# A receptance gate folded into a logarithm, and a new order of work in the chunk steps

### What is the reference?

```python
h = layernorm(x) * (1 + ca) + sa
k, v = Wk @ mix(h, time_mix_k), Wv @ mix(h, time_mix_v)
sr = sigmoid(Wr @ mix(h, time_mix_r))          # receptance
wkv = scan over t:  y = (e1*a + e2*v) / (e1*b + e2)
x = x + ga * (Wo @ (sr * wkv))
h = layernorm(x) * (1 + cb) + sb
logits = h @ gate_w.T
m, sel = top_k(logits, 2)                      # per choice n:
mask_n = (m_n - logits) / max(|logits|, m_n) > 0.02
weight_n = softmax(logits where not mask_n)[sel_n]   # the second without the first choice
x = x + gb * sum_n weight_n * expert[sel_n](h)  # silu(h@w1.T) * (h@w3.T) @ w2.T
```

### What does the change do?

The argument of the sigmoid is shifted instead of split by sign: ScalarE makes `rtop = relu(r + 33)` and `rexp = exp(33 - rtop)`, which is `exp(-r)` with a bound, VectorE still multiplies `1 + rexp` onto the denominator, `gfac = exp(-14 - ln(den * exp(-14)))` then follows from ScalarE alone, and `garg` falls away. The mean of denominator and numerator becomes two operations, the numerator's behind `den`. The two inverse standard deviations of a step share one `Ln` and one `Exp`; `norm2` stands between the two scans; `place` stands ahead of `decay_args`; the logits are copied after `yT`. On ScalarE the second modulation stands ahead of `negate_high`. On TensorE a step begins with keys, receptance and residual, the ranks go to the bank `pBack`, and the transposes back wait for the ranks to be read. In the routing `dif` takes the place of `eq`, and `mag` and the wide `dif` are gone.

```diff
 # TensorE, step(c)
                 if has1:
                     proj_k(c + 1, nxt)
+                    proj_r(c + 1, nxt)
...
+                if is0:
+                    pe.wait_ge(S("wog_ready"), 1)
+                else:
+                    pe.wait_ge(S("x1_ready"), c)
+                pe.matmul(pAttn[:], ident[:], xs[:, bass.ds(c * TILES, TILES), :], start=True, stop=False)
                 if not is0:
                     pe.wait_ge(S("xn2_ready"), c)
...
-                    if not (isinstance(c, int) and c == 1):
+                    if r is not None:
+                        pe.wait_ge(S("ranks_read"), r + 1)
+                    elif not (isinstance(c, int) and c == 1):
                         pe.wait_ge(S("rows_ready"), c - 1)
...
-                pe.matmul(pAttn[:], ident[:], xs[:, bass.ds(c * TILES, TILES), :], start=True, stop=False)
...
                 m.then_inc(S("attn_ready"), 1)
-                if has1:
-                    proj_r(c + 1, nxt)
 # ScalarE, step(c)
-                if has2:
-                    std1(c + 2)
-                if not is0:
-                    act.wait_ge(S("moments2_ready"), c)
-                    act.activation(xs[:, bass.ds((c - 1) * TILES, TILES), :], til(pAttn[:]), ACT.Copy)\
-                        .then_inc(S("x1_ready"), 1)
-                    std2(c - 1)
                 if has:
                     factors(c, buf, 1)
+                    act.wait_ge(S("r_ready"), c + 1)
+                    act.activation(rtop[:], pR[:], ACT.Relu, bias=rfloor[:, 0:1]).then_inc(S("rtop_ready"), 1)
+                if has2 or not is0:
+                    inv_std(c + 3, c + 2 if has2 else None, None if is0 else c - 1)
+                if not is0:
+                    take_x1(c - 1)
+                if has:
+                    act.wait_ge(S("rtop_ready"), c + 1)
+                    act.activation(rexp[:], rtop[:], ACT.Exp, scale=-1.0, bias=rfloor[:, 0:1]).then_inc(S("rexp_ready"), 1)
...
-                    act.activation(rabs[:], pR[:], ACT.Abs).then_inc(S("rabs_ready"), 1)
-                    act.wait_ge(S("rabs_ready"), c + 1)
-                    act.activation(rexp[:], rabs[:], ACT.Exp, scale=-1.0).then_inc(S("rexp_ready"), 1)
                 r = round_of(c, step.loop, odd)
+                if not is0:
+                    modulate2(c - 1)
                 if not isinstance(c, int):
                     negate_high(c)
-                if not is0:
-                    modulate2(c - 1)
...
-                    act.activation(lden[:], mean[:, 0, :], ACT.Ln).then_inc(S("lden_ready"), 1)
-                    act.wait_ge(S("garg_ready"), c + 1)
-                    act.activation(gfac[:], garg[:], ACT.Exp).then_inc(S("gfac_ready"), 1)
+                    act.activation(lden[:], mean[:, 0, :], ACT.Ln, scale=math.exp(-LOGSHIFT)).then_inc(S("lden_ready"), 1)
+                    act.wait_ge(S("lden_ready"), c + 1)
+                    act.activation(gfac[:], lden[:], ACT.Exp, scale=-1.0, bias=logshift[:, 0:1]).then_inc(S("gfac_ready"), 1)
 # VectorE: states, means, route, step
                 dve.tensor_tensor_scan(state[:, 0, 1:], f1, f2, 0.0, ALU.mult, ALU.add)
-                go()
+                norms()                              # shift1(c + 2), norm2(c - 1, go), go()
...
+                dve.wait_ge(S("states_ready"), c + 1)
+                dve.tensor_tensor(mean[:, 0, :], odds, state[:, 0, 0:CHUNK], ALU.add)\
+                    .then_inc(S("mean_ready"), 1)
+                go()
                 dve.tensor_tensor(ov, odds, pV[:], ALU.mult).then_inc(S("vprods_ready"), 1)
-                go(2)
-                dve.tensor_tensor(mean, state[:, :, 0:CHUNK], fac[:, buf, 2:4, :], ALU.add).then_inc(S("mean_ready"), 1)
...
+                dve.tensor_tensor(mean[:, 1, :], state[:, 1, 0:CHUNK], ov, ALU.add).then_inc(S("num_ready"), 1)
...
-                    m = dve.tensor_tensor(eq[:, g, w, :], logit, bc(best, 2, E), ALU.is_equal)
+                    m = dve.tensor_tensor(dif[:, g, w, :], logit, bc(best, 2, E), ALU.subtract)
-                    m = dve.tensor_tensor(pri, eq[:, g, w, :], bc(prio[:], 1, n), ALU.mult)
+                    m = dve.scalar_tensor_tensor(pri, dif[:, g, w, :], 0.0, bc(prio[:], 1, n), ALU.is_ge, ALU.mult)
...
-                    dve.tensor_tensor(d, logits, topb, ALU.subtract).then_inc(S("dif_ready"), 1)
-                    m = dve.scalar_tensor_tensor(mg, logits, -1.0, logits, ALU.mult, ALU.max)
-                    m = dve.tensor_tensor(lm, mg, topb, ALU.max)
+                    for n_ in range(2):
+                        m = dve.scalar_tensor_tensor(lim[:, n_, w, :], LL[:, n_, w, :], -1.0,
+                                                     bc(top[:, n_, w], 2, E), ALU.mult, ALU.max)
...
+                if r is not None:
+                    place(r)
                 if has1:
                     decay_args(c + 1)
                 if r is not None:
-                    place(r)
-                dve.wait_ge(S("lden_ready"), c + 1)
-                dve.scalar_tensor_tensor(garg[:], pR[:], 0.0, lden[:], ALU.min, ALU.subtract)\
-                    .then_inc(S("garg_ready"), 1)
-                if r is not None:
                     weigh(r)
+                dve.wait_ge(S("num_ready"), c + 1)
+                dve.wait_ge(S("gfac_ready"), c + 1)
+                dve.tensor_tensor(yT[:], mean[:, 1, :], gfac[:], ALU.mult).then_inc(S("yT_ready"), 1)
                 if not is0:
                     dve.wait_ge(S("logits_ready"), c)
                     dve.tensor_copy(LL[...], pLogit...).then_inc(S("logits_read"), 1)
-                dve.tensor_tensor(yT[:], mean[:, 1, :], gfac[:], ALU.mult).then_inc(S("yT_ready"), 1)
```

More of the change, by code:

```diff
@@ L1 @@
+import math
 from contextlib import ExitStack
@@ L52 @@
 CAP = 24.0
+RFLOOR = 33.0
+LOGSHIFT = 14.0
 JITTER2 = 0.02
@@ L85, in block_program @@
         pY, pFirstXt = pSmall[:, 384:384 + C], pSmall[:, 0:P]
-        def rank_bank(r):
-            at = pBack if isinstance(r, int) and r >= ROUNDS - 2 else pAttn
-            return at[:, 0:PAIRT * E], at[:, 128:128 + E], at[:, 144:144 + E]
+        pRank, pCount, pHalf = pBack[:, 0:PAIRT * E], pBack[:, 128:128 + E], pBack[:, 144:144 + E]
         ident = sb("ident", [P, P])
@@ L120, in block_program @@
         cap = sb("cap", [P, 1])
+        rfloor = sb("rfloor", [P, 1])
+        logshift = sb("logshift", [P, 1])
         prio = sb("prio", [P, E])
@@ L148, in block_program @@
         bn1 = sb("bn1", [P, TILES, 6])
[L149 to L152, removed]
         bn2 = sb("bn2", [P, TILES, 6])
-        mv2 = sb("mv2", [P, TILES, 2])
-        lnv2 = sb("lnv2", [P, TILES])
-        rstd2 = sb("rstd2", [P, TILES])
+        mv = sb("mv", [P, 2, TILES, 2])
+        lnv = sb("lnv", [P, 2, TILES])
+        rstd = sb("rstd", [P, 2, TILES])
+        shift = sb("shift", [P, TILES])
         xn = sb("xn", [P, TILES, C])
@@ L167, in block_program @@
         mean = carve(2, CHUNK)
-        rabs = sb("rabs", [P, CHUNK])
+        rtop = sb("rtop", [P, CHUNK])
         rexp = sb("rexp", [P, CHUNK])
         lden = sb("lden", [P, CHUNK])
-        garg = sb("garg", [P, CHUNK])
         gfac = sb("gfac", [P, CHUNK])
@@ L178, in block_program @@
         top = sb("top", [P, 2, PAIRT])
-        eq = sb("eq", [P, 2, PAIRT, E])
         pick = sb("pick", [P, 2, PAIRT, E])
@@ L184, in block_program @@
         dif = sb("dif", [P, 2, PAIRT, E])
-        mag = sb("mag", [P, 2, PAIRT, E])
         lim = sb("lim", [P, 2, PAIRT, E])
@@ L258, in block_program @@
         RANK_AT, PLAN_AT = 5, 7
+        STAGES, DIF_STAGE = 13, 8
         block = ctx.enter_context(nc.Block())
@@ L574, in proj_r @@
                 if not first:
-                    pe.wait_ge(S("garg_ready"), c)
+                    pe.wait_ge(S("rtop_ready"), c)
                 project(2, buf, pR, "r_ready")
@@ L581, in ranks @@
                 if ranks.step is not None:
-                    pe.wait_ge(S("x1_ready"), ranks.step)
+                    pe.wait_ge(S("rows_ready"), ranks.step - 1)
                 w = window(r)
@@ L585, in ranks @@
                 hv = hots[:, w, :].rearrange("p t e -> p (t e)")
-                pRank, pCount, pHalf = rank_bank(r)
                 pe.matmul(pRank[:, 0:n * E], before[:], hv, start=True, stop=False)
@@ L632, in step @@
                     turn1(c + 2)
[L633 to L636, removed]
                 if isinstance(c, int) and c == 1:
                     pe.wait_ge(S("wog_ready"), len(GATED) - 1)
-                if r is not None:
-                    pe.wait_ge(S("ranks_read"), r + 1)
-                pe.matmul(pAttn[:], ident[:], xs[:, bass.ds(c * TILES, TILES), :], start=True, stop=False)
                 if isinstance(c, int) and c == NCH - 1:
@@ L783, in _ @@
             ranks.step = None
-            for ready in ("z_ready", "vprods_ready", "garg_ready"):
+            for ready in ("z_ready", "vprods_ready", "rtop_ready"):
                 pe.wait_ge(S(ready), NCH)
```

(132 more changed lines are left out.)

### What did one profiled run look like?

One profiled execution on the slowest core, in us unless ns is written; L12 is line 12 of the kernel. 1 busy time (PEld: TensorE's weight loads), 2 busy tenths in 40 slices (PEclk: granted clock), 3 DMA queues, 4 the chain that ended last, 5 costly groups with the idle time before them and its releaser, 6 DMA issues.

```text
span 365.7 us, 7578 instructions
## 1 busy us (share of the span) xinstructions
PE 311.7 (85%) x1785; PEld 240.9 (66%) x1786; DVE 262.4 (72%) x767; ACT 185.2 (51%) x361; POOL 151.8 (42%) x186
## 2 busy tenths in 40 slices
PE   6966777696686937898999999999999999999970
PEld 3524335363343534776888888888888888888860
DVE  4588997978899997695766556665666656587671
ACT  4386798878886663435333333333333333555540
POOL 2050002057647767664667433333333333333340
PEclk9998998768988768999999999999999999999996
DMA  7699206071185114112223314311111111344942
GB/s 260 181 245 411 73 0 110 6 137 52 44 150 126 52 45 100 54 53 58 60 81 97 88 44 121 84 54 43 43 43 48 53 44 45 103 141 123 282 148 57
DMA packets 29913, 36.22 MB, mean 99 GB/s; under 512 B 4877, under 2 KB 21937, under 8 KB 29760
## 3 DMA queue, kind: packets, MB, share of 16 engines
q1 hardware_dynamic: 22416, 18.47, 19.2%
q0 software_dynamic: 6624, 16.86, 16.7%
q10 hardware_dynamic: 848, 0.60, 0.5%
HBM read 24.27 MB, written 12.09 MB: 99 GB/s over the span
## 4 chain that ended last, share of the span: by engine, by line
PE 62%; DVE 18%; ACT 8%; issue 6%; DMA 3%; POOL 1%; DVEq 0%; ACTq 0%; POOLq 0%; SPq 0%
PE bank L733 17%; PE bank L716 8%; PE bank L717 8%; PE bank L718 8%; PE bank L725 8%; PE bank L666 2%; DVE bn L1038 2%; DVE pmax L1113 2%; PE bank L641 1%; DVE arena L1130 1%; DMA wmod<-in_wmod 1%; ACT xn L829 1%; PE bank L529 1%; PE bank L623 1%; PE bank L647 1%
## 5 line engine op out<-in xcount | busy, mean ns | idle before, releaser
L487 POOL DMA_INDIRECT choice_rows<-arena,X x71 | 69.7, 981 | 112.7 <-ACT arena L982 98.2
L733 PE MATMUL bank<-w,arena 128*128 x568 | 75.6, 276 | 1.8 <-DVE xTl L1386 1.0
L982 ACT ACTIVATE arena<-bank,X 128x128 f32<-128x128 f32 x71 | 26.1, 367 | 94.1 <-PE bank L733 94.1
L733 PEld LDWEIGHTS bank<-w,arena 128*128 128x128 f32 x568 | 69.0, 192 | 3.1 <-issue 3.0
L1384 DVE CAST xTh<-bank 128x128 fp32r<-128x128 f32 x71 | 20.7, 291 | 64.7 <-PE bank L666 63.5
L716 PE MATMUL bank<-w13h,xTh 128*128 x142 | 62.2, 438 | 1.5 <-DVE xTl L1386 1.5
L718 PE MATMUL bank<-w13h,xTl 128*128 x142 | 56.0, 395 | 0.0
L717 PE MATMUL bank<-w,xTh 128*128 x142 | 56.0, 394 | 0.0
L972 ACT ACTIVATE arena<-bank 128x512 f32<-128x512 f32 x71 | 42.3, 598 | 23.4 <-PE bank L718 23.4
L1393 DVE TENSOR_TENSOR arena<-arena,bank 128x512 f32<-128x512 f32 x71 | 48.2, 679 | 2.9 <-ACT arena L972 2.5
L725 PE MATMUL bank<-ident,arena 128*128 128x128 f32 x284 | 42.8, 273 | 2.1 <-DVE arena L1399 1.9
(11 more groups left out here) (187 smaller groups left out, 476.2 us busy)
## 6 DMA issues: line engine op xcount, KB each, us to landing
X<-expert_rows SPq DMA_DIRECT2D x71, 65.0 KB, 1.9
w13h<-in_w POOLq DMA_DIRECT2D x8, 512.0 KB, 13.4
w<-in_w POOLq DMA_DIRECT2D x8, 512.0 KB, 7.5
hrow<-choice_rows SPq DMA_DIRECT2D x7, 512.0 KB, 4.9
w<-in_w SPq DMA_DIRECT2D x1, 2048.0 KB, 12.5
out<-xs SPq DMA_DIRECT2D x7, 256.0 KB, 4.8
choice_rows<-arena,X POOLq DMA_INDIRECT x71, 2.4
expert_rows<-padrow SPq DMA_DIRECT2D x16, 65.0 KB, 3.9
```

Of the source, the lines that this page charges most:

```text
L487: pool.indirect_dma_start(y_d, bass.IndirectOffsetOnAxis(ap=X[b][:, C:C + 1].bitcast(U32), axis=0), yy[b][:], None, bounds_check=2 * TOKEN ...
L733: m = pe.matmul(pY, hhT[b % 2][:, k * P:(k + 1) * P], w2[:, bass.ds(off + k * P, P)], start=k == 0, stop=k == FB - 1)
```

### What were the times without the change?

| what | value |
| --- | --- |
| median of 3 runs | 366.4 us |
| profiled execution, its own time | 367.52 us |
| span of the profile | 365.7 us |
| TensorE matmul busy | 311.7 us (85%) |
| VectorE busy | 262.4 us (72%) |
| ScalarE busy | 185.2 us (51%) |
| GpSimd busy | 151.8 us (42%) |
| mean granted TensorE clock | 0.934 |

### Did it help?

Run time went down by 1.5%.

The changed kernel took 361.4 us (median of 4 runs, 360.16 to 362.3) against 366.7 us: ratio 0.9853, 95% interval 0.9817 to 0.9889, so 5.3 us or 1.5% faster. The forecast was 357.7 us, between 351.5 and 364.0. The time lies in the range, and the gain is 0.6 of the one forecast. The profiled execution took 360.16 us with a span of 358.4 us; it was the fastest of the four, and the profiled one of before was above its median, so the two traces differ by 7.3 us where the medians differ by 5.3. All ratios leave out runs more than 1.5% above the fastest of the same kernel: three of the eleven with TensorE's old order (368.2 to 371.4 us; their kernel's median over all eleven is 365.45), and none of any other kernel.

A forecast was written before the change was run, and what follows sets the result against it. The prediction took VectorE to set the pace of the eight chunks before the expert stage. 5.4 us less work and 3.3 us less waiting, together 8.7 of 366.4 us, gave 357.7 us, between 351.5 and 364.0.

The forecast's parts named there:

- VectorE sets the pace, and 5.4 us less work: Eight chunks before the expert stage: VectorE limits them at 15.3 us a chunk, and the change removes 5.4 us of its work.
- 4.8 us for the vanished operation: VectorE, eight chunks: `garg`, 0.68 us each, goes; counted as 0.6 because operations overlap a little, 4.8 us in all.
- 1.8 for routing: VectorE, routing: wide `dif` and `mag` go, `lim` becomes two halves; 0.3 us saved in each of six rounds, 1.8 us.
- -1.2 for splitting the means: VectorE, each chunk: `mean` as two operations adds about 0.15 us a chunk, 1.2 us of extra work.
- the saving reaches the end: Expert stage behind the chunks: it keeps its length, so what a chunk saves should shorten the whole kernel.
- The residual leaves the path from `yT` to the statistics: TensorE: the 1.77 us residual product, issued early, no longer delays the output product; VectorE had idled 1.28 us before its statistics.
- the logits come sooner: Chunk step: logits arrive earlier because ScalarE modulates before it negates weights; no separate size given.
- A quarter of VectorE's idle time saved, 3.3 us: VectorE waits: a quarter of 1.9 us idle a chunk goes over seven chunks, 3.3 us, as not every chunk waits there.
- The 1.9 us a chunk: VectorE's idle time per chunk, from two stretches where it was busy 13.96 of 16 and 13.12 of 15 us.
- The way to the other side: TensorE: keys, receptance, residual precede `xn2` transposes; at low clock logits and output come 1.2 us later per chunk: 368.5 us; slower 0.09.

### Why was the prediction right in direction and too large in size?

**The main cause.** The kernel became 5.3 us faster (0.9853, 0.9817 to 0.9889) because VectorE has less work and TensorE's products come earlier, while a third part of the change gives some back. Folding the sigmoid takes one 0.68 us operation per chunk off VectorE: with the fold alone the kernel took 0.992 of the time before, 2.9 us less. TensorE's new order, receptance and residual early in the step, is worth another 3.5 us: with its old order put back the changed kernel took 0.9948 of the time before. Moving the second normalization between the scans costs 2.6 us: with it behind the second scan again the kernel took 358.3 us, 0.9781 of before. The first was added to the kernel before, the other two were taken back in the changed one, so they need not add up: 2.9 + 3.5 - 2.6 makes 3.8. The other 1.5 us belong to parts that no run took alone, such as routing, or to how the parts act together; the runs don't separate the two.

**VectorE sets the pace, and 5.4 us less work: right in the main.** The forecast counted 4.8 us for the vanished operation, 1.8 for routing and -1.2 for splitting the means. Over seven of the eight chunks VectorE's busy time fell by 4.0 us (95.8 to 91.8), over the whole span by 5.3 (262.4 to 257.1). With the fold alone it fell by 3.9 over the seven. So in the changed kernel the fold is all of it, and the 0.6 us that the forecast left for routing less splitting measured 0.1. With the second normalization behind the second scan again busy time fell by 4.9, 1.0 more than with the fold alone; why its place costs busy time isn't shown. That the saving reaches the end was right: from the eighth chunk's last operation on the kernel takes 227.8 us, before 228.4.

**The residual leaves the path from `yT` to the statistics: right, and it was about half of what TensorE's order is worth.** The statistics' wait for TensorE fell from 2.9 to 0.2 us over the seven chunks. With the residual alone late again the kernel took 0.9896 of the time before, with the receptance alone late 0.9899: about 1.6 us each, and each interval reaches into that of the changed kernel, so that each has half of the 3.5 us is likely rather than sure. The forecast had priced the receptance only as a danger. In fact its early place feeds ScalarE: where it came late, ScalarE stood idle 1.82 us in one chunk, and the deviations that VectorE wants stood behind it in the same queue. That the logits come sooner was also right, TensorE's wait for their input fell from 4.0 to 0.9 us, but VectorE had no wait for the logits before.

**A quarter of VectorE's idle time saved, 3.3 us: the step that failed.** Idle time fell by 1.5 us (11.0 to 9.5). The 1.9 us a chunk that the forecast began with came from two stretches; over seven chunks idle time was 1.6 us each, a quarter of which is 2.7 in all. More than that, the forecast looked only at waits that go. They did go: 6.9 us of waits became 0.2. But the diff also put the second normalization between the two scans, behind results that ScalarE makes only after a factor and a Relu, and VectorE waited there 3.6 us (1.9 for the inverse standard deviations, 1.7 for the rows that ScalarE copies out of the bank). The copy of the logits, now behind `yT`, added 1.3 us. With the normalization back behind the second scan, idle time was 8.1 us, 2.9 less than before, and the time 8.0 us less: near the 8.7 us forecast. The cost was in the diff: the second scan, 1.2 us of work that at this point waits for nothing from ScalarE, had been the cover for that wait.

**A limit that wasn't named.** VectorE doesn't set the pace in every chunk. ScalarE also makes the negated weights in four of the chunks, 2.0 us each. In the second and fourth chunk it was busy 13.33 of 14.18 and 12.23 of 12.97 us, and already before it was the fuller engine there. The second took 14.34 us before, 14.05 with the fold alone and 14.18 whether VectorE waits between the scans or not; less work on VectorE is worth next to nothing there.

**The way to the other side was real.** The forecast named receptance, which waits for ScalarE's Relu and stands ahead of the transposes, as what could eat the gain. Its price, 1.2 us per chunk, makes 367.3 us on top of 357.7 for eight chunks, not the 368.5 that it gave. In the changed kernel the gain isn't eaten; the Relu was moved early on ScalarE too, and TensorE waited 1.7 us for it in all. With the deviations put ahead of the Relu again that wait was 8.1 us, VectorE waited 7.0 us for the gate's factor at the end of its chunks, and the kernel took 367.1 us, no faster than before (1.0009) and slower than with the fold alone in the old order (363.1 us). So here the new order of TensorE does not pay while ScalarE makes the Relu late.

### What carries over to other kernels?

When a change moves an operation, list for each engine what the operation now waits for and what was working while it waited before; price the new waits as carefully as the ones that go. Operations that wait for no other engine, here a 1.2 us scan, are the cover for operations that do, so put them between a request and its use. Where two engines feed each other, try a new order on one together with the order on the other. And look at the busy share of every engine chunk by chunk: a chunk in which one engine is busy 94% of the time, here the second, has little to gain on another.

### What did the runs show of the hardware?

Operations on VectorE overlap at their ends where none needs the result of the one right before it: in one chunk of the changed kernel four of about 0.69 us begin at 51.38, 51.99, 52.59 and 53.19 us, so each costs 0.60 us. The first group of the receptance products takes 1.12 us in one stretch of a run and 2.08 in another of the same run, with the granted clock at 1.00 and 0.63, means over the two stretches. Where TensorE is in the chain this counts: with the deviations first on ScalarE, receptance, residual and transposes took 3.3 us in the one stretch and 6.6 in the other. Single runs of that kernel lay between 363.7 and 368.4 us; whether the clock makes that spread, isn't shown.
